# First stage of a graph attention kernel: order of statistics, dots, high and low parts changed

**Profile.** The page is one execution under the profiler, slowest core; times in us unless marked ns, Lnnn a source line. Parts: engine busy times, 40 slices in busy tenths (PEclk is TensorE's granted clock), DMA queues, the critical chain, the costliest instruction groups (busy, mean ns, idle before and its releaser), DMA issues.

```text
span 245.8 us, 4561 instructions; the slowest of 8 cores (239.5 to 245.8 us)
## 1 busy us (share of the span) xinstructions
PE 215.9 (88%) x1734; PEld 124.0 (50%) x1734; DVE 184.2 (75%) x324; ACT 145.7 (59%) x211; POOL 22.5 (9%) x57
## 2 busy tenths in 40 slices
PE   0689909978899899999896999999789999999993
PEld 0289903534455555455453555555345555555551
DVE  2547849499999996999996786999867389961105
ACT  2296798559977954968663783938644525544000
POOL 2347870000000000000000000000000000000000
PEclk9999999999799999999997999999979999999998
DMA  6860999999640513022000002020000022000004
GB/s 155 296 233 8 164 155 165 167 175 163 121 85 3 87 11 77 0 89 85 3 1 0 3 0 78 10 85 3 1 3 1 0 88 84 4 0 3 0 0 171
DMA packets 6955, 17.07 MB, mean 69 GB/s; under 512 B 788, under 2 KB 788, under 8 KB 6934
## 3 DMA queue, kind: packets, MB, share of 16 engines
q0 software_dynamic: 2304, 8.39, 20.9%
q1 hardware_dynamic: 4480, 8.39, 10.1%
q10 hardware_dynamic: 150, 0.01, 0.0%
HBM read 20.98 MB, written 4.19 MB: 102 GB/s over the span
## 4 chain that ended last, share of the span: by engine, by line
PE 43%; DVE 26%; issue 12%; ACT 10%; POOL 4%; DMA 3%; DVEq 1%; SPq 0%; ACTq 0%; POOLq 0%
PE acc L798 11%; PE acc L799 11%; PE acc L800 11%; DVE prob_lo L624 6%; DVE score L610 4%; DVE best L543 3%; DVE gated L597 3%; PE acc L862 3%; DMA x_sb<-in_x 3%; DVE dot_junk L503 2%; ACT open_d L364 2%; DVE x_sb L648 2%; ACT h_hi L350 2%; PE acc_rest L811 2%; PE acc_rest L815 2%
## 5 line engine op out<-in xcount | busy, mean ns | idle before, releaser
L798 PE MATMUL acc<-h_hi,prob_hi 128*128 128x460 f16 x256 | 93.2, 364 | 1.3 <-DVE prob_lo L617 1.2
L799 PE MATMUL acc<-h_lo,prob_hi 128*128 128x460 f16 x256 | 93.1, 364 | 0.0
L800 PE MATMUL acc<-h_hi,prob_lo 128*128 128x460 f16 x256 | 93.0, 363 | 0.0
L402 ACT ACTIVATE prob<-score,dots 128x512 f32<-128x512 f32 x64 | 43.9, 719 | 45.4 <-DVE score L610 45.2
L610 DVE SCALAR_TENSOR_TENSOR score<-s_row,d_steep,gated 128x512 f32<-128x512 f32 x64 | 45.4, 749 | 1.5 <-DVE gated L590 0.2
L624 DVE SCALAR_TENSOR_TENSOR prob_lo<-prob,prob_hi 128x1024 f16<-128x1024 f32 x31 | 37.8, 1220 | 9.3 <-ACT prob_hi L417 9.3
L417 ACT ACTIVATE prob_hi<-prob 128x1024 f16<-128x1024 f32 x31 | 32.8, 1058 | 13.9 <-PE acc L800 11.9
L800 PEld LDWEIGHTS acc<-h_hi,prob_lo 128*128 128x128 f16 x256 | 25.2, 99 | 26.1 <-issue 2.0
L798 PEld LDWEIGHTS acc<-h_hi,prob_hi 128*128 128x128 f16 x256 | 25.1, 98 | 21.7 <-DVE prob_lo L617 1.7
L799 PEld LDWEIGHTS acc<-h_lo,prob_hi 128*128 128x128 f16 x256 | 25.2, 98 | 19.4 <-issue 1.6
L364 ACT ACTIVATE open_d<-mask,dots 128x512 f16<-128x512 f16 x48 | 31.1, 708 | 0.4 <-issue 0.4
(11 more groups left out here) (72 smaller groups left out, 198.0 us busy)
## 6 DMA issues: line engine op xcount, KB each, us to landing
mask<-in_adj POOLq DMA_DIRECT2D x16, 512.0 KB, 11.0
x_sb<-in_x SPq DMA_DIRECT2D x8, 512.0 KB, 9.9
out<-x_sb SPq DMA_DIRECT2D x16, 256.0 KB, 2.1
score<-in_w_dst ACTq DMA_DIRECT2D x1, 2.0 KB
score<-in_w_src ACTq DMA_DIRECT2D x1, 2.0 KB
score<-in_b ACTq DMA_DIRECT2D x1, 0.0 KB
w_sb<-in_w ACTq DMA_DIRECT2D x1, 4.0 KB, 8.8
```

Of the source, the lines that this page charges most:

```text
L402: nc.scalar.activation(prob[:, q % 2, half, :], score[:, q % 2, half, :], ACT.Exp, bias=dots[:, j, 0:1]).then_inc(prob_ready, 1)
L798: nc.tensor.matmul(out_main, p_hi, hi[:, 0:MAIN], start=start, stop=False)
L799: nc.tensor.matmul(out_main, p_hi, lo[:, 0:MAIN], start=False, stop=False)
L800: last = nc.tensor.matmul(out_main, p_lo, hi[:, 0:MAIN], start=False, stop=stop)
```

**Old kernel.**

| | before |
|---|---|
| time, median of 3 runs | 246.92 us (246.03 to 247.68) |
| the profiled execution's own time | 247.99 us |
| its span, slowest core | 245.8 us (cores 239.5 to 245.8) |
| PE busy | 215.9 us, 88% |
| DVE busy | 184.2 us, 75% |
| ACT busy | 145.7 us, 59% |
| first multiply of a unit (L798) starts at | 54.84 us |
| mean granted clock of PE, slowest core | 0.976 |
| ACT h_full, each of 16 tiles (L344) | 12.6 us in all |

**Task.**

```python
h = jnp.maximum(_layernorm(x, axis=-1), 0.0)           # x: 8 x 2048 x 512, f32
s_src = jnp.einsum('bnh,h->bn', h, attn_w_src)
s_dst = jnp.einsum('bnh,h->bn', h, attn_w_dst)
scores = leaky_relu(s_src[:, :, None] + s_dst[:, None, :] + attn_b[0], 0.2)
adj = adj.astype(f32) + jnp.eye(N)[None]               # adj: 8 x 2048 x 2048, int32
scores = jnp.where(adj == 0, -jnp.inf, scores)
attn = softmax(scores, axis=-1)
out = x + jnp.einsum('bij,bjh->bih', attn, h)
```

**Patch.** On DVE all statistics come first and the dots behind them. On ACT the spread weight rows are no longer copied ahead of the first tile: w_dst_b and the bias are copied behind two tiles, w_src_b much later, from a bank that PE fills after the first two low parts. The high parts of pairs 5, 6, 7 are made first; the low parts made by PE are those of tiles 10 to 15 and no longer of 4 to 9, those of DVE of pairs 0 to 4. In block 0, ACT opens pairs 0 and 1 and no longer 0 to 3; DVE opens the rest. POOL issues the first adjacency load behind pair 5's scalars (before: pair 4's), and so on. In the tables for blocks 2 and 3 the searches, masks, fold, gates and the PE steps spread_s and turn_best stand later; spread_gate stays.

```diff
-    ACT_OPENS_0 = 4
-    PE_LO = [4, 5, 6, 7, 8, 9]
-    DVE_LO = [0, 1, 5, 6, 7]
+    ACT_OPENS_0 = 2
+    PE_LO = [10, 11, 12, 13, 14, 15]
+    DVE_LO = [0, 1, 2, 3, 4]
...
-        for k, at in enumerate((6, 7, 8, 9, 9, 10, 11, 11)):
+        for k, at in enumerate((6, 7, 9, 10, 11, 11, 12, 12)):
             SEARCH_AT[b, k] = K * (b - 2) + at
...
-        for g, at in enumerate((4, 6, 7, 9)):
+        for g, at in enumerate((4, 7, 9, 10)):
             MASK_AT[b, g] = K * (b - 2) + at
-    SUM_S_AT = {1: (0, 1), 2: (K, K, K + 1), 3: (2 * K, 2 * K, 2 * K + 1, 2 * K + 1)}
-    H_LO_AT = {0: 5, 1: 6, 2: 7}
-    S_AT = {1: 3, 2: 2, 3: 2}
-    FOLD_AT = {1: 4, 2: 3, 3: 3}
-    GATES_AT = {1: 5, 2: 4, 3: 4}
-    SPREAD_S_AT = {1: 9, 2: 7, 3: 7}
-    TURN_AT = {1: 11, 2: 9, 3: 9}
+    SUM_S_AT = {1: (0, 1), 2: (K, K + 1, K + 2), 3: (2 * K, 2 * K + 1, 2 * K + 2, 2 * K + 2)}
+    H_HI_ORDER = [5, 6, 7, 0, 1, 2, 3, 4]
+    H_LO_AT = {0: 2, 1: 3, 2: 4}
+    S_AT = 3
+    FOLD_AT = 4
+    GATES_AT = 5
+    SPREAD_S_AT = {1: 9, 2: 8, 3: 8}
+    TURN_AT = {1: 11, 2: 10, 3: 10}
     SPREAD_GATE_AT = {1: 13, 2: 11, 3: 11}
...
             for k in range(K):
                 norm_scalars(k)
-                if k >= K - G:
-                    load_adj(0, k - (K - G))
+                if k >= K - G + 1:
+                    load_adj(0, k - (K - G + 1))
+            load_adj(0, G - 1)
...
-            act.wait_ge(rows_spread, 1)
-            nc.scalar.activation(w_dst_b[:, :], acc_rest[:, 0:H], ACT.Copy).then_inc(spread_taken, 1)
-            nc.scalar.activation(w_src_b[:, :], turn_ps[:, :, :].rearrange("p w i -> p (w i)"), ACT.Copy).then_inc(spread_taken, 1)
-            nc.scalar.activation(bias_steep[:, :], acc[BANKS - 1][:, 0:1], ACT.Copy, scale=STEEP).then_inc(spread_taken, 1)
             for t in range(T):
                 normalise(t)
-                if t in (2, 3, 5, 7, 9, 11, 13):
-                    take_turned((2, 3, 5, 7, 9, 11, 13).index(t))
-                if t in (4, 6, 8, 10, 12, 14, 15):
-                    take_dots((4, 6, 8, 10, 12, 14, 15).index(t))
+                if t == 1:
+                    act.wait_ge(rows_spread, 1)
+                    nc.scalar.activation(w_dst_b[:, :], acc_rest[:, 0:H], ACT.Copy).then_inc(spread_taken, 1)
+                    nc.scalar.activation(bias_steep[:, :], turn_ps[:, 0, 0:1], ACT.Copy, scale=STEEP).then_inc(spread_taken, 1)
+                if t in (3, 5, 7, 9, 11, 13, 15):
+                    take_turned((3, 5, 7, 9, 11, 13, 15).index(t))
+                if t in (5, 7, 9, 11, 13, 15):
+                    take_dots((5, 7, 9, 11, 13, 15).index(t))
+            high_part_of_h(5)
+            take_dots(len(TURNED) - 1)
+            open_pair(0, 0)
+            high_part_of_h(6)
+            open_pair(0, 1)
+            high_part_of_h(7)
             high_part_of_h(0)
+            for m in range(2):
+                low_part_of_h(m)
+            act.wait_ge(rows_spread, 2)
+            nc.scalar.activation(w_src_b[:, :], acc[BANKS - 1][:, 0:H], ACT.Copy).then_inc(spread_taken, 1)
+            take_s_row(0)
+            for m in range(2, len(PE_LO)):
+                low_part_of_h(m)
             high_part_of_h(1)
-            open_pair(0, 0)
-            open_pair(0, 1)
             high_part_of_h(2)
-            open_pair(0, 2)
-            open_pair(0, 3)
-            high_part_of_h(3)
-            low_part_of_h(0)
-            low_part_of_h(1)
-            high_part_of_h(4)
-            low_part_of_h(2)
-            low_part_of_h(3)
-            take_s_row(0)
-            low_part_of_h(4)
-            low_part_of_h(5)
             take_gate_row(0)
             for u in range(2):
                 exponentials(u)
                 high_half(u)
-            high_part_of_h(5)
             exponentials(2)
             exponentials(3)
             high_halves(1)
-            high_part_of_h(6)
-            high_part_of_h(7)
+            high_part_of_h(3)
+            high_part_of_h(4)
...
-            norm_stats(0)
-            norm_stats(1)
-            norm_stats(2)
-            norm_stats(3)
-            sum_dot(4, 0)
-            norm_stats(4)
-            sum_dot(6, 0)
-            norm_stats(5)
-            sum_dot(8, 0)
-            norm_stats(6)
-            sum_dot(10, 0)
-            norm_stats(7)
-            sum_dot(11, 0)
-            sum_dot(12, 0)
-            sum_dot(13, 0)
+            for k in range(K):
+                norm_stats(k)
+            for t in SUMMED[:6]:
+                sum_dot(t, 0)
             make_masks(0, 0)
-            sum_dot(14, 0)
-            sum_dot(15, 0)
+            for t in SUMMED[6:]:
+                sum_dot(t, 0)
+            make_masks(0, 1)
             set_s_steep(0)
-            make_masks(0, 1)
+            open_pair(0, 2)
             set_s_lo(0)
             search(0, 1)
+            open_pair(0, 3)
+            search(0, 2)
+            search(0, 3)
             make_masks(0, 2)
             open_pair(0, 4)
-            search(0, 2)
             open_pair(0, 5)
-            search(0, 3)
             search(0, 4)
             search(0, 5)
...
             pe.wait_ge(consts_ready, CONSTS)
-            spread_rows()
+            spread_first_rows()
...
-            for m in range(4):
+            for m in range(2):
                 sum_h_lo(m)
+            spread_last_row()
             spread_s(0)
-            for m in range(4, len(PE_LO)):
+            for m in range(2, len(PE_LO)):
                 sum_h_lo(m)
+            pe.wait_ge(spread_taken, 3)
             pe.wait_ge(searched, K - 3)
             keep_clock(8)
             turn_best(0)
```

More of the change, by code:

```diff
@@ L497, in sum_dot @@
                 if n == 0:
+                    dve.wait_ge(spread_taken, 1)
+                if (t, column) == (S_SUMMED[0], 1):
                     dve.wait_ge(spread_taken, 3)
@@ L507, in low_part_of_h @@
                 tiles = slice(2 * k, 2 * (k + 1))
-                dve.wait_ge(h_hi_ready, k + 1)
+                dve.wait_ge(h_hi_ready, H_HI_ORDER.index(k) + 1)
                 nc.vector.tensor_tensor(h_lo[:, tiles, 0:H], h_full[:, tiles, :], h_hi[:, tiles, 0:H],
@@ L555, in set_s_steep @@
                 tiles = slice(FIRST[b], FIRST[b] + W)
-                dve.wait_ge(spread_taken, 3)
+                dve.wait_ge(spread_taken, 2)
                 for t in range(tiles.start, tiles.stop):
@@ L604, in score_unit @@
                     dve.wait_ge(d_steep_ready, 1)
+                    dve.wait_ge(spread_taken, 3)
                 if j == 0:
@@ L716, in _ @@
                     low_halves(q + 1)
-                if b + 1 < Q and k == GATES_AT[b + 1]:
+                if b + 1 < Q and k == GATES_AT:
                     gates(b + 1)
@@ L734, in _ @@
                             sum_dot(t, 1)
-                    if k == S_AT[b + 1]:
+                    if k == S_AT:
                         set_s_steep(b + 1)
                         set_s_lo(b + 1)
-                    if k == FOLD_AT[b + 1]:
+                    if k == FOLD_AT:
                         fold(b + 1)
@@ L754, in spread_s @@
                 else:
-                    pe.wait_ge(spread_taken, 3)
+                    pe.wait_ge(spread_taken, 2)
                 for w in range(W):
@@ L843, in sum_dots @@
                 pe.wait_ge(h_turned_ready, k + 1)
-                if k == 0:
-                    pe.wait_ge(spread_taken, 3)
                 if k >= DOT_BANKS:
@@ L855, in sum_h_lo @@
                 t = PE_LO[m]
-                pe.wait_ge(h_hi_ready, t // 2 + 1)
+                pe.wait_ge(h_hi_ready, H_HI_ORDER.index(t // 2) + 1)
                 if m == 0:
@@ L866, in keep_clock, with spread_first_rows, spread_last_row @@
             def keep_clock(count):
+                pe.wait_ge(h_hi_ready, H_HI_ORDER.index(0) + 1)
                 for _ in range(count):
                     nc.tensor.matmul(acc[BANKS - 1][:, 0:H], ident_h[:, 0, :], h_hi[:, 0, 0:H], start=True, stop=True)
-            def spread_rows():
+            def spread_first_rows():
                 pe.wait_ge(rows_loaded, 48)
[L874 to L877, removed]
+                nc.tensor.matmul(turn_ps[:, 0, 0:1], ones_row, bias_row, start=True, stop=True)
+                nc.tensor.matmul(acc_rest[:, 0:H], ones_row, w_row[:, 0, :], start=True,
+                                 stop=True).then_inc(rows_spread, 1)
+            def spread_last_row():
+                pe.wait_ge(turned_dots_ready, len(TURNED))
+                nc.tensor.matmul(acc[BANKS - 1][:, 0:H], ones_row, w_row[:, 1, :], start=True,
                                  stop=True).then_inc(rows_spread, 1)
             pe.wait_ge(consts_ready, CONSTS)
-            spread_rows()
+            spread_first_rows()
             pe.wait_ge(columns_loaded, 16)
```

**Estimate beforehand.** PE was taken to bound the blocks, and block 0's gates, waiting for PE, to end the first stage. 246.9 - 2.8 - 1.7 = 242.4, stated as 242.8 us for possible losses, range 240.0 to 246.2.

**After the run.** The kernel now needs 3.2% less time.

| | before | after |
|---|---|---|
| time, median | 246.75 us (246.03 to 247.68, 4 runs) | 239.07 us (238.12 to 239.32, 4 runs) |
| ratio, 95% interval | | 0.968 [0.9637, 0.9722] |
| the profiled execution's own time | 247.99 us | 238.12 us |
| span, slowest core (all cores) | 245.8 us (239.5 to 245.8) | 236.0 us (231.9 to 236.0) |
| mean of the 8 spans | 242.6 us | 233.4 us |

The two profiled executions lie 9.9 us apart, the medians 7.7 us.

What follows compares the result with a forecast made beforehand.

Steps and rivals of the forecast that it cites:

- 2.8 us for the first stage: Ahead of block 0's gates: PE turns the fold's result sooner, so maxima come at 46.3 and not 49.10 us.
- 1.7 us for PE's waits in blocks 1 and 2: At turn_best: half of PE's 4.3 us of waiting for the s row won, about 1.5 to 2 us.
- 0.4 us back for the clock or DVE: On the whole time: some gain lost to the clock or DVE, so 242.8 us instead of 242.4.
- the fold would come no earlier: First stage, DVE: first search still waits for ACT's pairs near 36.3 us, so the fold comes at about 46.0 us.
- PE, at full clock, would be through by 42 to 44 us: First stage: PE's low parts, started earlier with hardly a gap, end at 42 to 44 us; the fold becomes the limit.
- the point at which the last turned dot is taken: First stage: PE may start its low parts there, at about 32.5 us, some 4.5 us earlier.
- The strongest rival: Blocks 2 and 3: fold one iteration later, PE stands 3 us more in each, 250 us; slower by over 1%: 0.09.

**Why the prediction was right in direction and too small.**

The forecast was 242.8 us, 4.1 us less; the kernel took 239.07 us, 7.7 us less, just under the stated range (240.0). It had two terms, 2.8 us for the first stage and 1.7 us for PE's waits in blocks 1 and 2, and took 0.4 us back for the clock or DVE. The parts below are those of the profiled pair, which lies 9.9 us apart and not 7.7.

**The main cause is that PE no longer waits at turn_best in blocks 1 and 2, where it turns the row maxima for the next block, and the term for it was the step that failed.** The forecast took half of PE's 4.3 us of waiting as won, which it put at 1.5 to 2 us (half is 2.15) and added up as 1.7; the blocks of the slowest core became 7.0 us shorter. With nothing changed but that spread_s (PE writes the next block's s row into PSUM) and turn_best of blocks 2 and 3 stand one unit later in PE's list, the kernel took 242.0 us against 248.74 (ratio 0.978 [0.967, 0.988]); with all the tables (the places of searches, masks, fold and gates too), 241.82 against 248.23 (0.974 [0.970, 0.979]). On the slowest core of the profile the blocks went from 191.0 to 184.0 us. Three parts make up these 7.0 us:

- The wait. Before, PE stood 2.14 us in each of the two blocks until ACT had copied the s row out of the PSUM bank that turn_best writes next. ACT copies it only behind the next pair's exponentials and high parts. Block 1 on the slowest core, before:

```profile
126.41 0.42 DVE L551 TENSOR_TENSOR best_one<-best 128x512 f16<-128x512 f16 x1
...
130.69 0.58 ACT L384 ACTIVATE s_row<-turn_ps 128x512 f32<-128x512 f32 x1
...
131.41 0.58 PE L768 MATMUL turn_ps<-ident_h,best_one 128*128 128x128 f16 x4 [2.14 <-ACT s_row L384]
```

  and after:

```profile
126.11 0.58 ACT L386 ACTIVATE s_row<-turn_ps 128x512 f32<-128x512 f32 x1
...
127.41 0.42 DVE L554 TENSOR_TENSOR best_one<-best 128x512 f16<-128x512 f16 x1
...
128.01 0.39 PE L763 MATMUL turn_ps<-ident_h,best_one 128*128 128x128 f16 x4
```

  One unit (2.63 us at full clock) later the row is ready. On cores that kept their clock, block 1 went from 44.8 to 43.9 us and block 2 from 45.9 to 44.3, 2.5 us together. That is somewhat above the 1.7 us of the forecast. With PE's two places moved alone it was 3.7 us; the later places on DVE took back in these blocks what they gave at the border of block 0.
- The clock, to which the forecast gave no price in the blocks. On the slowest core, PE was granted half clock for 3.4 us right behind each wait. With nine matmuls put into the idle 2.14 us and nothing else changed, no core lost its clock in these blocks, they took 44.8 and 45.9 us everywhere instead of 46.5 and 47.6 on the disturbed cores, and the time fell to 244.82 us against 248.23. So about 3.4 us of the slowest core's 7.0 came from the clock (46.5 - 44.8 and 47.6 - 45.9). The core shown is no exception: in 13 of the 14 later executions of the kernel before, the slowest core had a mean granted clock of 0.975 to 0.977, as here (0.976). The whole change has no wait of that length there, and no such stretch, as the windows of its slowest core around the same places show (from:to, length, then busy us and instructions of PE, weight load, DVE, ACT and POOL, then the granted clock, 1.00 in both, DMA share, GB/s):

```profile
118.00:134.00 16.00, 13.85 (x135) 7.77 (x134) 15.22 (x25) 12.54 (x18) 0.00 (x0) 1.00 0.01 2
165.00:180.00 15.00, 14.19 (x136) 7.95 (x135) 14.21 (x24) 10.01 (x15) 0.00 (x0) 1.00 0.01 2
```

  Before, the same core had 0.86 over 12 us at both places. The digit 7 was on the page of before, in slices 21 and 29; the forecast passed over it.
- The border of block 0, 1.0 us, which the forecast overlooked: with searches and masks of block 2 moved later, DVE reaches block 0's sums sooner, and the first unit of block 1 takes 2.94 us and not 3.75, which is 0.8 of it. When only PE's places were moved, block 0 kept its 48.5 us.

**The first stage: its 2.8 us were met on the slowest core of the profile by luck, as the reasons were not.** The forecast was that the fold would come no earlier (near 46.0 us) but that PE, at full clock, would be through by 42 to 44 us and turn right behind it, 2.8 us earlier. On the slowest core the turn did come 2.8 us earlier, but the fold ended at 42.56 us, 2.9 us earlier than before, and PE was late again: it ran its low parts until 44.1 us, at half clock until about 42 (2.04 us for two passes at first, 1.02 at last), then 1.8 us of filler matmuls (keep_clock), and turned at 45.87. The forecast, which blamed the low parts alone for the late turn before, had not seen that the same filler stood there too (low parts ended at 46.90, turn at 48.68). The fold was misjudged because the point at which the last turned dot is taken was put at 32.5 us and came at 29.7. The forecast named both causes, the copied rows and the statistics behind the dots, but gave neither a length. Before, the first pair's shift was ready at 7.38 us, and ACT stood until 10.97 us for the spread rows and copied them first; later it stood 3.4 us for the shifts of the last four pairs (0.54, 1.09, 0.83 and 0.90 us). POOL's and ACT's instructions of the normalisation before, on the slowest core:

```profile
7.19 0.19 POOL L318 TENSOR_TENSOR shift<-minus_mean,rstd 128x2 f32<-128x2 f32 x1
...
10.97 0.60 ACT L430 ACTIVATE w_dst_b<-acc_rest 128x512 f32<-128x512 f32 x1 [6.98 <-PE acc L877]
11.46 0.59 ACT L431 ACTIVATE w_src_b<-turn_ps 128x512 f32<-128x512 f32 x1
...
11.99 2.23 ACT L344 ACTIVATE h_full<-x_sb,shift,rstd 128x512 f32<-128x512 f32 x3
...
24.37 0.81 ACT L344 ACTIVATE h_full<-x_sb,shift,rstd 128x512 f32<-128x512 f32 x1 [1.09 <-POOL shift L318]
```

and after:

```profile
9.40 1.52 ACT L346 ACTIVATE h_full<-x_sb,shift,rstd 128x512 f32<-128x512 f32 x2 [5.40 <-POOL shift L319]
```

After, ACT waits for a shift only 0.46 us more in all, and the last h_full ends at 27.1 us and not at 31.8.

On the six cores whose clock rose early, at 33 to 36 us, the story was the one forecast but for the earlier fold: the turn follows the fold within 0.1 us and the first multiply comes at 47.9 to 50.0 us. On the other two it rose at 39.4 and 42.3 us, the turn came 1.9 and 3.3 us behind the fold, and one of these two set the profile's span. Why the clock rose late on these two stays open. Averaged over the cores, the first stage gave 4.3 us, more than the 2.8.

Of its parts that were tried, the order of the high parts is the large one. With those of pairs 0 and 1 made first again, PE's low parts start 7 us behind the last h_full instead of 3, and the first multiply is 3.5 us later in the mean; the time, 242.64 us against 248.74, is too scattered to price it by itself. Putting the statistics ahead of the dots is a small one: with them between the dots again the first multiply was 1.6 us later in the mean, and the kernel was no slower (237.6 us against 248.23, ratio 0.959 [0.953, 0.965]). The late row copies and the earlier adjacency issue were not tried alone; that the copies held ACT back is read from the rows above and not shown by a run.

**The two gains are not independent.** With the first stage changed and the tables left as before, the first multiply came 4.7 us earlier in the mean, but the kernel gained only 3.4 us (244.82 against 248.23): the wait at turn_best was there, and 13 of 16 core-blocks (one block on one core) lost their clock behind it, against 6 of 16 before. In the mean span of the eight cores the first stage alone gave 2.9 us, the tables alone 4.9, and both together 9.2. In the time, which the slowest core sets, this does not show: 1.4% and 2.6% alone, 3.2% together.

**The strongest rival did not come.** The fear was that DVE's fold, an iteration later, would leave PE standing 3 us more per block (250 us). After the change turn_best waits for the fold by 0.2 us in all on the slowest core. Before, the turn of block 1 came 4.6 us behind the end of the fold (126.83 and 131.41 us), after it 0.2 us (127.83 and 128.01): that slack took up the shift, and nearly all of it.

The Trainium skill, "TensorE: Matmul & The Clock Gate", "Terms" and "What's actually happening", states that the throttled clock is half of the full one and prices a stretch at its length times the share of the clock that is missing. For 3.4 us at half that would be an estimated 1.7 us. This case's traces agree in blocks 1 and 2 (46.5 against 44.8, 47.6 against 45.9 us) and differ in block 0, where a stretch of the same 3.4 us costs nothing (48.5 us with and without): there PE waits 4.1 us for prob_lo on a core that kept its clock and 2.8 us on one that did not.

**What to carry to other kernels.**

When one engine's instruction waits for a row that another prepares late, first try it one unit later in its own list alone: moving two of PE's steps by one unit gave about as much here as all the changed tables (0.978 [0.967, 0.988] and 0.974 [0.970, 0.979]). A wait of PE in the middle of dense work has a second price, the clock behind it; look at the granted clock right behind each idle stretch of every core, and count it for the slowest. When a part of a change looks small on the average core, ask which cores are the slowest and by what they are slow; here it was two half-clock stretches before, and a clock that rose 4 to 10 us later than on the others after.

**What the runs showed of the hardware.**

- An idle stretch of PE of only 2.14 us (2.5 us in block 1 of the kernel with the first stage alone) amid dense matmuls was followed by 3.4 us at 1.2 GHz on some cores and not on others, with the same program: of the 16 cases (blocks 1 and 2 on eight cores) 6 before, 13 when the first stage alone was changed, none when the idle stretch was filled. In the five kernels whose longest idle stretches in these blocks were 0.8 to 1.2 us (the whole change, the tables alone, PE's places alone, and the whole change with the statistics or with the high parts put back) none of the 80 core-blocks lost its clock. What picks the cores stays open; the runs only show that it changes when the work ahead is shifted in time. Block 0 has an idle stretch of 2.1 us on every core too, and 3.4 us at half clock followed on 6 of 8 cores before and on 3 of 8 after.
- A half-clock stretch of 3.4 us costs 1.6 to 1.7 us in blocks 1 and 2 and nothing in block 0, where PE otherwise waits 1.3 us longer for DVE's prob_lo (4.1 against 2.8 us).
- The clock's first rise came at 32.6 to 42.3 us on the eight cores of one execution, though they all began their low parts within 2.1 us of one another (29.1 to 31.2 us). The two late ones had their first multiply at 50.6 and 52.0 us, the rest at 47.9 to 50.0.
